# Two of the V tile's eight side taps, premultiplied by ScalarE and added by GpSimd

## The chip, the core and the metric

The kernel runs on one core of one Trainium2 chip. Its five engines have queues of their own that run in program order and meet only at semaphores: TensorE (PE, with weight loads shown as PEld), VectorE (DVE), ScalarE (ACT), GpSimd (POOL) and SyncE (SP), which here issues transfers. The metric is the device time of one execution in microseconds; several runs are given by their median.

## The reference, cut to what matters

The input is x with 8 images, 192 channels, 128 x 128 pixels, float32. Two layers follow, each x + f(groupnorm(x)). Layer 1 (Fourier-like transforms) is not touched. Layer 0 is a channel attention:

```python
b, c, h, w = x.shape
qkv = conv2d(conv2d(x, w_qkv), w_dw, groups=3 * c, pad=1)
q, k, v = jnp.split(qkv, 3, axis=1)
...
attn = jnp.einsum('bnwd,bnvd->bnwv', q, k) * temperature
attn = jax.nn.softmax(attn, axis=-1)
out = jnp.einsum('bnwv,bnvd->bnwd', attn, v)
```

Here x is already group-normalised; the first convolution is 1x1 (192 to 576 channels) and the second is depthwise 3x3, so each of the 576 channels takes nine taps: a centre and eight side taps. The heads (4 of them) attend along the image's width, over all channels and rows of a head, and a 1x1 projection is added to x.

## The kernel before, in words

Layer 0 works through the 8 images (b). An image is cut into 16 chunks (i) of 8 rows. The 576 channels lie in five tiles of 128 partitions: tiles 0 to 3 hold q and k (and the odd rest of v), tile 4, the V tile, holds most of v. The tiles are worked in three units, u = 0 (tiles 0, 1), u = 1 (tiles 2, 3) and u = 2 (tile 4).

The softmax of an image needs all its rows, so an image is worked twice: as head (convolutions, scores) and, while the next image is head, as tail (attention times v, projection, addition to x). Image 0 as head has no tail beside it; images 1 to 7 have one. After image 7 a loop of its own finishes the last tail. While image b is head, the statistics for the group normalisation of image b + 1 are taken too, except when b is 7.

Each engine has its order written out by hand, by chunk and slot (three slots to a chunk):

- PE, slot 0: `products` of the V tile into py, then for the tail four `attend` groups (the rows show 16 matmul records to a group, all into the one bank pO), the first two projections, then `consume(i, 0)` (turning a part of v, norms, scores of unit 0). Slots 1 and 2: products of units 0 and 1 of the next chunk, `consume` of unit 1, the other projections, and the turning of the V tile (`turn_v`).
- ACT, slot 0: `move_y(i, 2)` (two halo rows kept, products moved from py to y, then the centre tap: y times a weight column, written to dwo), then `move_o` of the tail: four moves from pO to o, then `squares_and_ext(i, 0)`. An attend group from the second on waits for the `move_o` of the group before it.
- DVE: the eight side taps of each tile (`depthwise`, each a scalar_tensor_tensor dwo = y * w + dwo at line 606), 16 for unit 0, 16 for unit 1, 8 for unit 2; between them the tail's additions (`add`, line 620), its statistics, and the next image's statistics (`take_stats`). The centre tap must be there first.
- POOL: issues the transfers of the next image's rows for the statistics (`load_stats`, lines 255 and 256) into one buffer pair sA, sB, each when the one before has been read.
- SP: all other loads and stores of layer 0.

The list STATS says which statistics chunks DVE takes in which chunk: the last entry of a list is taken after unit 2, those before it after unit 0.

Of the kernel before, what the change touches and what calls it, by code (L numbers as in the profile page):

```python
# [6 lines left out]
ALU = mybir.AluOpType  # L7
ACT = mybir.ActivationFunctionType
AX_X = mybir.AxisListType.X

C, H, W = 192, 128, 128
# [6 lines left out]
def at_least(eng, sem, n):  # L18

    if not (isinstance(n, int) and n <= 0):  # L20
        eng.wait_ge(sem, n)
# [19 lines left out]
R = 8  # L41
NCH = H // R
# [3 lines left out]
TILES = 5  # L46
# [3 lines left out]
LAST_ROWS = [(2, 4), (6, 3)]  # L50
NPI = TILES * (len(HEAD_ROWS) + (NCH - 1) * len(TAIL_ROWS))
TAPS = [(dh, dw) for dh in range(3) for dw in range(3) if (dh, dw) != (1, 1)]
TAP_OPS = TILES * len(TAPS)
UNIT_END = [16, 32, 40]
EXT = HC - 32
SMV, SMA, SMP = 20, 7, 2
GNV, GNA = 11, 1
# [3 lines left out]
def pieces(i):  # L61
    return HEAD_ROWS if i == 0 else LAST_ROWS if i == NCH - 1 else TAIL_ROWS


def piece(b, i, t=0, n=0):

    return b * NPI + (0 if i == 0 else TILES * (len(HEAD_ROWS) + (i - 1) * len(TAIL_ROWS))) + t * len(pieces(i)) + n
# [7 lines left out]
def layer0(nc, ctx, B, x, x1, ident, groups, w_qkv, w_dw, w_proj, temp, qk_rows, gn1):  # L75


    def sb(name, shape):
        return ctx.enter_context(nc.sbuf_tensor(name, shape, F32))

    def sem(name):
        return ctx.enter_context(nc.semaphore(name))
# [5 lines left out]
    wdw = sb("wdw", [128, TILES, 9])  # L88
# [9 lines left out]

    y = sb("y", [128, TILES, RH, W])
    zero = sb("zero", [128, W])  # L100
    dwo = sb("dwo", [128, TILES, R, W])
    sq = sb("sq", [128, PX])
    vT = sb("vT", [128, H, HEADS, HC])
# [34 lines left out]
    y_done, y_moved = sem("y_done"), sem("y_moved")  # L138
    y_kept, y_edge = sem("y_kept"), sem("y_edge")
    centre, taps = sem("centre"), sem("taps")  # L140
    sq_ready, sq_used = sem("sq_ready"), sem("sq_used")
    v_turned, v_moved = sem("v_turned"), sem("v_moved")
    av_done, o_moved = sem("av_done"), sem("o_moved")
# [8 lines left out]
    def turn(b, i, k):  # L152


        start = 2 if isinstance(b, int) and b == 0 else TURNS * b
        at = (i, k)
        later = 0 if isinstance(b, int) and b == B - 1 else (at >= (NCH - 2, 1)) + (at >= (NCH - 2, 2))
        return start + 4 * i + k + later
# [10 lines left out]
    STATS = [[0]] + [[2 * n - 1, 2 * n] for n in (1, 2)] + [[n + 2] for n in range(3, NCH - 2)] + [[], []]  # L169

    def img(t, b):
        return t[b] if isinstance(b, int) else t[bass.ds(b, 1)].rearrange("o c h w -> (o c) h w")
# [13 lines left out]
    with nc.Block() as block:  # L186
# [61 lines left out]
        @block.gpsimd  # L248
        def _(pool):
            nc.gpsimd.memset(st[:], 0.0).then_inc(cleared, 1)  # L250

            def load_stats(b, i):

                pool.wait_ge(s_used, b * NCH + i)
                pool.dma_start(sA[:], img(x, b)[0:CA, R * i:R * i + R, :]).then_inc(s_in, 16)
                pool.dma_start(sB[:], img(x, b)[CA:C, R * i:R * i + R, :]).then_inc(s_in, 16)

            if B > 1:
                with pool.Fori(1, B) as b:
                    for i in range(NCH):  # L260
                        load_stats(b, i)

        @block.tensor
        def _(pe):
# [17 lines left out]
            def consume(b, i, u):  # L282

                g = b * NCH + i
                pe.wait_ge(taps, g * TAP_OPS + UNIT_END[u])
                if u == 2:
# [145 lines left out]
        def _(act):  # L432
# [14 lines left out]
            def move_y(b, i, u):  # L447

                g = b * NCH + i

                at_least(act, taps, (g - 1) * TAP_OPS + UNIT_END[u])
                for t in UNITS[u]:

                    if i == 0:
                        act.activation(y[:, t, 0, :], zero[:], ACT.Copy).then_inc(y_kept, 1)
                    else:
                        act.activation(y[:, t, 0:2, :], y[:, t, R:R + 2, :], ACT.Copy).then_inc(y_kept, 1)

                act.wait_ge(y_kept, g * TILES + UNITS[u][-1] + 1)
                if i == NCH - 1:  # L460
                    for t in UNITS[u]:
                        act.activation(y[:, t, R + 1, :], zero[:], ACT.Copy).then_inc(y_edge, 1)
                for t in UNITS[u]:
                    for n, (r0, k) in enumerate(pieces(i)):
                        act.wait_ge(y_done, piece(b, i, t, n) + 1)
                        act.activation(y[:, t, r0:r0 + k, :], py[piece(0, i, t, n) % 2][:, 0:k * W],  # L466
                                       ACT.Copy).then_inc(y_moved, 1)

                if u < 2:
                    at_least(act, sq_used, (g - 1) * 4 + 2 * u + 2)  # L470
                else:
                    at_least(act, v_turned, turn(b, i - 1, 3) + 1 if i else turn(b - 1, NCH - 1, 3) + 1)
                if i == NCH - 1:
                    act.wait_ge(y_edge, b * TILES + UNITS[u][-1] + 1)
                for t in UNITS[u]:
                    act.wait_ge(y_moved, piece(b, i, t, len(pieces(i))))
                    act.activation(dwo[:, t], y[:, t, 1:R + 1, :], ACT.Copy, scale=wdw[:, t, 4:5]).then_inc(centre, 1)  # L477

            def move_ext(b, i, u):
                act.wait_ge(v_turned, turn(b, i, u) + 1)  # L480
                act.activation(vT[:, R * i:R * i + R, 2 * u:2 * u + 2, 32:HC],
                               pV[:, 0:R * 2 * EXT].rearrange("p (r a c) -> p r a c", r=R, a=2), ACT.Copy).then_inc(v_moved, 1)
# [36 lines left out]
            def squares_and_ext(b, i, u):  # L519
                g = b * NCH + i  # L520
                act.wait_ge(taps, g * TAP_OPS + UNIT_END[u])
                for k, t in enumerate(UNITS[u]):
# [6 lines left out]
            def body(head, tail, nxt):  # L529
                for i in range(NCH):  # L530
                    for u in range(3):
                        if u == 0:
                            move_y(head, i, 2)
                        elif i + 1 < NCH:
                            move_y(head, i + 1, u - 1)
                        elif nxt is not None:
                            move_y(nxt, 0, u - 1)
                        if i == NCH - 2 and u and nxt is not None:
                            move_sum(u - 1, group_turn(head, u - 1, False))
                            if u == 2:  # L540
                                group_root(group_turn(head, 1, False), g0_a)
                        if tail is not None and u == 0:
                            move_o(tail, i, 0)
                            move_o(tail, i, 1)
                        if u < 2:
                            squares_and_ext(head, i, u)
                        else:
                            move_v(head, i, 0)
                            move_v(head, i, 1)
                        if u == 0:  # L550
                            if i + 1 < NCH:
                                normalise(head, i + 1)
                            elif nxt is not None:
                                normalise(nxt, 0)
# [24 lines left out]
        def _(dve):  # L579
# [15 lines left out]
            def depthwise(b, i, u):  # L595
                g = b * NCH + i
                dve.wait_ge(centre, g * TILES + UNITS[u][-1] + 1)
                n = g * TAP_OPS + (UNIT_END[u - 1] if u else 0)
                for k, (dh, dw) in enumerate(TAPS):
                    lo, hi = max(1 - dw, 0), min(W + 1 - dw, W)  # L600
                    for j, t in enumerate(UNITS[u]):
                        if k:

                            dve.wait_ge(taps, n - len(UNITS[u]) + 1)
                        out = dwo[:, t, :, lo:hi]
                        dve.scalar_tensor_tensor(out=out, in0=y[:, t, dh:dh + R, lo + dw - 1:hi + dw - 1],  # L606
                                                 scalar=wdw[:, t, 3 * dh + dw:3 * dh + dw + 1], in1=out, op0=ALU.mult,
                                                 op1=ALU.add).then_inc(taps, 1)
                        n = n + 1
# [1088 lines left out]
def conv_preact(nc, B, x, out, w0, w1):  # L1698

    x1 = nc.dram_tensor("x1", [B, C, H, W], F32).ap()  # L1700
    with ExitStack() as outer:
        gn1 = outer.enter_context(nc.sbuf_tensor("gn1", [128, B, 4], F32))
        with ExitStack() as ctx:
            layer0(nc, ctx, B, x, x1, gn1=gn1, **w0)
        layer1(nc, B, x1, gn1, w0["ident"], w1, out)
# [23 lines left out]
```

## Time and profile before

| what | value |
|---|---|
| time, median of 3 runs | 10318.33 us (10301.06 to 10323.38) |
| profiled execution, span | 10318.7 us |
| busy in the span: PE, DVE, ACT, POOL | 84%, 82%, 39%, 4% |
| DVE taps (line 606) | 5120 instructions, 6194.6 us |
| mean granted TensorE clock | 0.898 |

Layer 0 fills the first 7500 us or so, layer 1 the rest. Busy shares of the whole span are means over both. Times in the rows are counted from the span's start. A wait row says which instruction of an engine stood idle, and which other instruction released it. Matmul ends are modelled, and the granted clock is 1.00 at TensorE's upper level (2.4 GHz) and 0.50 at its lower one (1.2 GHz).

### The profile page before, as it was taken

How to read it: one execution, taken by the hardware profiler on the slowest of the kernel's cores; microseconds unless marked ns; L12 is line 12 of the kernel's file. 1: busy time of each engine (PE TensorE's matmuls, PEld its weight loads, DVE VectorE, ACT ScalarE, POOL GpSimd, SP SyncE). 2: the span in 40 equal slices, each digit the busy share in tenths (PEclk: the TensorE clock that was granted, in tenths of full speed). 3: DMA queues.
4: the chain of work that ended last, by engine and by line, in shares of the span. 5: the costliest groups of instructions: out<-in, count | busy, mean ns of one | idle time of the engine just before them, and what ended most of it. 6: DMA issues, size and time to landing. Idle time of an engine off the chain costs nothing. (4 is left out here: it accounts for less than half of the span.)

```text
span 10318.7 us, 119659 instructions
## 1 busy us (share of the span) xinstructions
PE 8717.2 (84%) x42548; PEld 4273.0 (41%) x42548; DVE 8482.6 (82%) x7837; ACT 4023.5 (39%) x5909; POOL 375.5 (4%) x662
## 2 busy tenths in 40 slices
PE   6988889888888888888888888888888884878776
PEld 3444444444444444444444444444443332447422
DVE  7998999899899989998998999899934655643344
ACT  2443444344344434443443444344337774223100
POOL 0000000000000000000000000000001222000000
PEclk9887999899999989998998999899986666989888
DMA  3111221121121212211221221111145553557699
GB/s 85 31 33 29 62 62 49 53 59 53 47 62 55 56 47 60 58 53 53 55 59 44 59 59 52 35 46 46 35 137 141 149 142 81 151 101 94 205 359 348
DMA packets 321954, 877.96 MB, mean 85 GB/s; under 512 B 78973, under 2 KB 139182, under 8 KB 301742
## 3 DMA queue, kind: packets, MB, share of 16 engines
q1 hardware_dynamic: 251566, 598.46, 22.1%
q0 software_dynamic: 50432, 172.27, 6.0%
q10 hardware_dynamic: 19456, 100.68, 2.4%
q8 instruction: 300, 4.92, 0.2%
q14 instruction: 200, 1.64, 0.1%
HBM read 585.75 MB, written 285.47 MB: 84 GB/s over the span
## 5 line engine op out<-in xcount | busy, mean ns | idle before, releaser
L606 DVE SCALAR_TENSOR_TENSOR dwo<-y,wdw,dwo 128x1016 f32<-128x1016 f32 (+1 forms) x5120 | 6194.6, 1269 | 92.7 <-ACT dwo L477 52.2
L466 ACT ACTIVATE y<-py 128x512 f32<-128x512 f32 (+1 forms) x1360 | 778.2, 572 | 2432.5 <-PE py L279 2432.5
L278 PE MATMUL py<-xA,wqA 128*128 128x512 f32 (+1 forms) x2720 | 1495.9, 633 | 20.9 <-issue 11.1
L279 PE MATMUL py<-xB,wqB 64*128 64x512 f32 (+1 forms) x2720 | 1503.7, 634 | 0.0
L304 PE MATMUL pS<-sq,qkmask 128*32 128x256 f32 x4096 | 1113.6, 421 | 218.1 <-ACT sq L525 218.1
L350 PE MATMUL pP<-o,wp 128*64 128x512 f32 (+1 forms) x1920 | 896.3, 610 | 84.0 <-ACT o L495 84.0
L279 PEld LDWEIGHTS py<-xB,wqB 64*128 64x128 f32 x2720 | 414.1, 191 | 996.2 <-issue 989.4
L338 PE MATMUL pO<-aT,vT 128*48 128x128 f32 x7520 | 536.5, 286 | 309.7 <-ACT o L495 309.0
L278 PEld LDWEIGHTS py<-xA,wqA 128*128 128x128 f32 x2720 | 419.5, 194 | 846.7 <-issue 818.9
L525 ACT ACTIVATE sq<-dwo 128x1024 f32<-128x1024 f32 x512 | 538.5, 1052 | 565.7 <-PE pS L304 560.4
L304 PEld LDWEIGHTS pS<-sq,qkmask 128*32 128x32 f32 x4096 | 443.7, 118 | 663.7 <-ACT sq L525 235.3
L477 ACT ACTIVATE dwo<-y,wdw 128x1024 f32<-128x1024 f32 x640 | 703.9, 1140 | 11.8
L1579 PE MATMUL pp<-ct,w2s 96*128 96x512 f32 x768 | 444.4, 740 | 222.0 <-DMA pxA<-x 220.3
L338 PEld LDWEIGHTS pO<-aT,vT 128*48 128x48 f32 x7520 | 411.0, 127 | 482.6 <-ACT o L495 398.4
L296 PEld LDWEIGHTS pV<-eye,dwo 128*128 128x128 f32 x4096 | 519.9, 203 | 190.0 <-issue 123.6
L314 PEld LDWEIGHTS pS<-dwo 64*128 64x128 f32 x8192 | 534.0, 207 | 134.1 <-issue 133.8
L314 PE MATMUL pS<-dwo 64*128 64x128 f32 x8192 | 583.1, 297 | 0.0
L296 PE MATMUL pV<-eye,dwo 128*128 128x32 f32 x4096 | 527.8, 285 | 30.0 <-DVE dwo L606 19.6
L350 PEld LDWEIGHTS pP<-o,wp 128*64 128x64 f32 (+1 forms) x1920 | 300.1, 166 | 590.6 <-issue 557.1
L1595 DVE TENSOR_TENSOR pxA<-pp,pxA 128x512 f32<-128x512 f32 x256 | 177.1, 692 | 329.1 <-PE pp L1579 329.1
L495 ACT ACTIVATE o<-pO 128x512 f32<-128x512 f32 x459 | 271.9, 592 | 438.0 <-PE pO L338 438.0
L1579 PEld LDWEIGHTS pp<-ct,w2s 96*128 96x128 f32 x768 | 176.4, 237 | 489.4 <-issue 444.2
(197 smaller groups left out, 7631.0 us busy)
## 6 DMA issues: line engine op xcount, KB each, us to landing
rA<-x_in SPq DMA_DIRECT2D x138, 512.0 KB, 5.5
x<-rA SPq DMA_DIRECT2D x128, 512.0 KB, 2.8
fxA<-x SPq DMA_DIRECT2D x128, 512.0 KB, 4.3
pxA<-x SPq DMA_DIRECT2D x64, 1024.0 KB, 27.9
out<-pxA ACTq DMA_DIRECT2D x64, 1024.0 KB, 9.6
xA<-x_in SPq DMA_DIRECT2D x112, 512.0 KB, 5.2
sA<-x_in POOLq DMA_DIRECT2D x112, 512.0 KB, 4.5
rB<-x_in SPq DMA_DIRECT2D x138, 256.0 KB, 6.1
```

The lines of the kernel that those rows point to most:

```text
L278: pe.matmul(p, wqA[:, t * 128:t * 128 + 128], xA[:, i % 2, c], start=True, stop=False)
L279: pe.matmul(p, wqB[half, t * 128:t * 128 + 128], xB[half, c], start=False, stop=True).then_inc(y_done, 1)
L296: mm = pe.matmul(pV[:, r * 2 * EXT:(r + 1) * 2 * EXT], dwo[:, tq, r, :], ext, start=(r == 0), stop=True, skip_group_check=True)
L304: mm = pe.matmul(pN[32 * j:32 * j + 32], qkmask[:], sq[:, c * 256:(c + 1) * 256], start=False, stop=(i == NCH - 1 and c == PX // 256 - 1), ...
L314: pe.matmul(pS[a][:, u * W:(u + 1) * W], dwo[64 * a:64 * a + 64, tq, r, :], dwo[64 * a:64 * a + 64, tk, r, :], start=(first and r == 0), s ...
L338: mm = pe.matmul(out[64 * a:64 * a + HC, r * W:(r + 1) * W], vT[:, R * i + 4 * j + r, 2 * p + a, :], aT[:, 2 * p + a, :], start=True, stop ...
L350: mm = pe.matmul(pP[j][0:hi - lo, :], wp[:, p, lo:hi], src[:, p, j * 512:(j + 1) * 512], start=(p == 0), stop=(p == 1))
L466: act.activation(y[:, t, r0:r0 + k, :], py[piece(0, i, t, n) % 2][:, 0:k * W], ACT.Copy).then_inc(y_moved, 1)
L477: act.activation(dwo[:, t], y[:, t, 1:R + 1, :], ACT.Copy, scale=wdw[:, t, 4:5]).then_inc(centre, 1)
L525: act.activation(sq[:], dwo[:, t].rearrange("p r w -> p (r w)"), ACT.Square).then_inc(sq_ready, 1)
L606: dve.scalar_tensor_tensor(out=out, in0=y[:, t, dh:dh + R, lo + dw - 1:hi + dw - 1], scalar=wdw[:, t, 3 * dh + dw:3 * dh + dw + 1], in1=ou ...
L1579: pe.matmul(ps[(PIECES * i + k) % BANKS][:], w[:, m, :], ct[:, s, j * 512:(j + 1) * 512], start=True, stop=True).then_inc(done, 1)
```

## The change

The V tile keeps six side taps on DVE. The two others, (0, 1) and (2, 1), which need no trimming at the image's edges, go by halves (4 rows each): ACT multiplies a half of y by the tap's weight into a new buffer `tapped`, and GpSimd adds `tapped` to dwo in place. There is one buffer, so each ACT multiplication from the second on waits for the addition before it (semaphore summed_up). DVE waits for all four additions ahead of its six taps on this tile. On GpSimd's queue the statistics loads are ordered around these additions, chunk by chunk, to match the order in which DVE reads them.

```diff
-TAP_OPS = TILES * len(TAPS)
-UNIT_END = [16, 32, 40]
+POOLED = [(0, 1), (2, 1)]
+V_TAPS = [t for t in TAPS if t not in POOLED]
+TAP_OPS = (TILES - 1) * len(TAPS) + len(V_TAPS)
+UNIT_END = [16, 32, 38]
...
+    tapped = sb("tapped", [128, R // 2, W])
...
+            def add_taps(b, i):
+
+                for n in range(4):
+                    v = dwo[:, 4, 4 * (n % 2):4 * (n % 2) + 4, :]
+                    pool.wait_ge(scaled, 4 * (b * NCH + i) + n + 1)
+                    nc.gpsimd.tensor_tensor(v, v, tapped[:], ALU.add).then_inc(summed_up, 1)
+
+            def chunks(b, nxt):
+                for i in range(NCH):
+                    if nxt is not None:
+                        for c in STATS[i][:-1]:
+                            load_stats(nxt, c)
+                    add_taps(b, i)
+                    if nxt is not None:
+                        for c in STATS[i][-1:]:
+                            load_stats(nxt, c)
+
+            chunks(0, 1 if B > 1 else None)
+            if B > 2:
+                with pool.Fori(1, B - 1) as b:
+                    chunks(b, b + 1)
             if B > 1:
-                with pool.Fori(1, B) as b:
-                    for i in range(NCH):
-                        load_stats(b, i)
+                chunks(B - 1, None)
...
                     act.activation(dwo[:, t], y[:, t, 1:R + 1, :], ACT.Copy, scale=wdw[:, t, 4:5]).then_inc(centre, 1)
+                if u == 2:
+
+                    for n in range(4):
+                        (dh, dw), r = POOLED[n // 2], 4 * (n % 2)
+                        at_least(act, summed_up, 4 * g + n)
+                        act.activation(tapped[:], y[:, 4, dh + r:dh + r + 4, :], ACT.Copy,
+                                       scale=wdw[:, 4, 3 * dh + dw:3 * dh + dw + 1]).then_inc(scaled, 1)
...
                 n = g * TAP_OPS + (UNIT_END[u - 1] if u else 0)
-                for k, (dh, dw) in enumerate(TAPS):
+                if u == 2:
+                    dve.wait_ge(summed_up, 4 * g + 4)
+                for k, (dh, dw) in enumerate(V_TAPS if u == 2 else TAPS):
```

## Rows read from the trace of the kernel before

**Rows 1.** The page: span, and busy time of each engine.

```profile
span 10318.7 us, 119659 instructions
PE 8717.2 (84%) x42548; PEld 4273.0 (41%) x42548; DVE 8482.6 (82%) x7837; ACT 4023.5 (39%) x5909; POOL 375.5 (4%) x662
```

**Rows 2.** Stretches of images 0, 2, 7: length, busy by engine, granted clock, DMA.

```profile
414.50:820.90 406.40, 362.57 (x1410) 170.17 (x1409) 404.41 (x353) 167.41 (x240) 8.65 (x16) 0.82 0.11 31
2112.60:2668.40 555.80, 495.27 (x2559) 236.57 (x2557) 553.30 (x521) 232.98 (x340) 10.82 (x20) 0.98 0.20 57
6800.40:7356.80 556.40, 496.01 (x2560) 236.87 (x2560) 531.04 (x480) 232.99 (x341) 0.00 (x0) 0.98 0.15 43
```

**Rows 3.** Waits of PE, 2200 to 6200 us: total, times, longest.

```profile
PE pO L338 <- ACT o L495: 186.6, 204, 1.4
...
PE pV L296 <- DVE dwo L606: 1.8, 2, 1.3
```

**Rows 4.** Timeline of DVE, one chunk of image 2: start, length, instruction.

```profile
2223.78 19.10 DVE L606 SCALAR_TENSOR_TENSOR dwo<-y,wdw,dwo 128x1016 f32<-128x1016 f32 x16
...
2246.38 19.10 DVE L606 SCALAR_TENSOR_TENSOR dwo<-y,wdw,dwo 128x1016 f32<-128x1016 f32 x16
...
2266.60 10.46 DVE L606 SCALAR_TENSOR_TENSOR dwo<-y,wdw,dwo 128x1016 f32<-128x1016 f32 x8
2276.98 0.69 DVE L591 BATCH_NORM_STATS2 bn<-sA 128x6 f32<-128x512 f32 x1
```

**Rows 5.** Timeline of PE in the same chunk: attend groups and the idle time before each.

```profile
2242.67 1.08 PE L338 MATMUL pO<-aT,vT 128*48 128x128 f32 x16
2245.16 1.08 PE L338 MATMUL pO<-aT,vT 128*48 128x128 f32 x16 [1.40 <-ACT o L495]
2246.93 1.08 PE L338 MATMUL pO<-aT,vT 128*48 128x128 f32 x16 [0.70 <-ACT o L495]
```

**Rows 6.** Timeline of ACT in the same chunk: centre tap and moves out of pO.

```profile
2243.47 1.15 ACT L477 ACTIVATE dwo<-y,wdw 128x1024 f32<-128x1024 f32 x1
2244.53 0.58 ACT L495 ACTIVATE o<-pO 128x512 f32<-128x512 f32 x1
2246.28 0.60 ACT L495 ACTIVATE o<-pO 128x512 f32<-128x512 f32 x1 [1.18 <-PE pO L338]
```

**Rows 7.** Groups by line, ACT, 1000 to 6200 us: busy, mean ns, idle before.

```profile
L477 ACT ACTIVATE dwo<-y,wdw 128x1024 f32<-128x1024 f32 x447 | 491.6, 1140 | 8.3
...
L457 ACT ACTIVATE y<-y 128x256 f32<-128x256 f32 x420 | 153.7, 404 | 1.1
```

**Rows 8.** Groups by line, DVE and POOL, whole span.

```profile
L606 DVE SCALAR_TENSOR_TENSOR dwo<-y,wdw,dwo 128x1016 f32<-128x1016 f32 x3840 | 4680.7, 1266 | 83.6 <-ACT dwo L477 52.2 <-issue 8.6
...
L620 DVE TENSOR_TENSOR rA<-pP,rA 128x512 f32<-128x512 f32 x256 | 165.0, 678 | 61.4 <-PE pP L350 61.4
...
L1210 POOL MEMSET in<- 128x2340 f32 x1 | 2.0, 2047 | 3.5 <-POOLq L880 3.5
```

**Rows 9.** Timeline, end of DVE's statistics and POOL's next transfers.

```profile
2223.19 0.67 DVE L592 BATCH_NORM_STATS2 bn<-sB 64x6 f32<-64x512 f32 x1
...
2224.50 0.56 POOL L255 DMA_DIRECT2D sA<-x_in  x1 [54.37 <-DVE bn L592]
...
2225.09 0.53 POOL L256 DMA_DIRECT2D sB<-x_in  x1
```

**Rows 10.** Timeline of PE in image 0: a stop in the turning of V.

```profile
577.67 1.12 PE L324 MATMUL pV<-eye,dwo 128*128 128x128 f32 x4 [2.65 <-ACT vT L486]
```

**Rows 11.** Stretches of image 0 (columns as in rows 2): after that stop, another stop, after it.

```profile
577.70:594.30 16.60, 16.60 (x46) 8.21 (x48) 16.60 (x16) 5.23 (x8) 0.00 (x0) 0.51 0.17 47
681.90:687.70 5.80, 0.15 (x1) 0.00 (x0) 5.80 (x6) 1.75 (x2) 0.00 (x0) 0.86 0.48 136
687.70:696.40 8.70, 8.67 (x38) 6.30 (x40) 8.70 (x8) 2.90 (x4) 0.00 (x0) 0.50 0.00 0
```

**Rows 12.** Timeline of image 0: ACT's square and PE's norms.

```profile
588.28 1.04 ACT L525 ACTIVATE sq<-dwo 128x1024 f32<-128x1024 f32 x1
...
589.98 3.62 PE L304 MATMUL pS<-sq,qkmask 128*32 128x256 f32 x8
```

More of the change, by code:

```diff
@@ L140, in layer0 @@
     centre, taps = sem("centre"), sem("taps")
+    scaled, summed_up = sem("scaled"), sem("summed_up")
     sq_ready, sq_used = sem("sq_ready"), sem("sq_used")
```

## The prediction

> **What bounds the kernel now.** I read the page's busy line first. VectorE (DVE) is busy 8482.6 us and TensorE (PE) 8717.2 us of the 10318.7 us span, so neither share names the limit [rows 1]. The change lies in layer 0, so I then took stretches of equal work there: eight chunks inside image 0, which has no previous image to finish; ten chunks inside image 2, which has; and ten chunks inside image 7, where no statistics of a next image are taken [rows 2]. In image 2 a chunk takes 55.58 us and DVE is busy 99.6% of it, as if DVE were the limit. Image 7 is the test that this trace holds for free: DVE has 22.3 us less to do over ten chunks (531.0 against 553.3 us), PE and ScalarE (ACT) have the same work (496.0 and 233.0 us), and the time is the same, 556.4 against 555.8 us. So DVE work taken out of a chunk comes back as DVE idle time: with a tail, PE's loop takes 55.6 us whatever DVE does.
>
> The waits say the same. In 2200 to 6200 us PE waited 186.6 us for ACT's moves out of pO, and only 1.8 us for DVE's taps [rows 3]. PE's loop is therefore its matmuls plus its hand-overs with ACT, and DVE runs just in front of it.
>
> **Where the stop will be.** DVE's chunk is 16 taps, adds and statistics of the tail, 16 taps, adds, the V tile's 8 taps, statistics [rows 4]. On PE a chunk's first slot is products of the V tile, four attend groups, two projections, then consume. All four attend groups write the one bank pO, so each waits until ACT has moved the group before it: 1.40 us before the second group, 0.70 before the third [rows 5]. ACT is why the first of these is longer: the first group ended at 2243.75 (2242.67 + 1.08), but ACT was still on the V tile's centre tap and began the move at 2244.53; the second group started at 2245.16, 0.05 us after that move ended [rows 6]. So at this one place ACT is later than PE, and whatever ACT does between the centre tap and the first move_o delays PE by its whole length. The new loop stands exactly there: move_y(head, i, 2) comes directly ahead of move_o(tail, i, 0).
>
> **What the change removes.** Two of the V tile's eight taps per chunk: 10.46 us for eight is 1.31 us each [rows 4], 2.6 us a chunk, 335 us over 128 chunks of DVE time. By image 7 this gives nothing in the 112 chunks with a tail. In image 0 it can give up to 16 x 2.6 = 42 us.
>
> **What it adds on the path.** ACT premultiplies four half tiles into the single buffer tapped, and from the second on waits until GpSimd (Pool) has added the one before. Thus four ACT passes and three Pool adds stand in series in front of move_o; the fourth add runs beside it.
> - ACT, 128x512 from SBUF to SBUF: 0.40 us for 256 columns and 1.14 for 1024 [rows 7], so between them 0.65 us; the 512-column move at 0.60 is the lower bound [rows 6]. Four: 2.6 us (2.4).
> - Pool add, 128x512 with two inputs: Pool does no arithmetic in this trace. Lower bound: DVE's add of this shape, 0.68 us. Pool's one long row is a memset, 2.05 us for 2340 columns, or 0.45 us for 512 [rows 8]; at that rate two reads and a write make 1.34 us, which I take, as it is Pool's own. Upper: one DVE tap in flight ahead of each, 1.27 us [rows 8], so 2.61 us. Three: 4.0 us (2.0 to 7.8).
> - Hand-overs: ACT to PE 0.05 us, as above. DVE's statistics ended at 2223.86 and Pool's next transfer began at 2224.50, 0.64 us later [rows 9]. Three from Pool at 0.05 and three to Pool at 0.35, halfway: 1.2 us (0.3 to 2.1).
>
> Together T = 7.8 us a chunk (4.7 to 12.5).
>
> By the Trainium skill, page "GPSIMD Engine Reference", section "Performance versus the Vector engine", a two-input add on GpSimd takes 4497 ns for 2048 columns; a quarter of it, 1.12 us, is an estimate from that page, would make T 7.1 us, and no run here shows it.
>
> **The clock.** PE now stands still 1.40 + 7.8 = 9.2 us each chunk at that place. In image 0 a 2.65 us stop was followed by 16.6 us at a granted clock of 0.51 (1.2 GHz of 2.4), and a stop of 5.65 us (5.80 less 0.15 busy) by 8.70 us at 0.50, with PE busy throughout [rows 10, 11]. At half clock that costs 8.1 and 4.35 us of work. Now the interior of image 2 runs at 0.98 [rows 2], so there is something to lose. I take 4.35 us, from the stop nearest in length; bounds 0 and 8.1.
>
> So a chunk with a tail grows by 7.8 + 4.35 = 12.15 us, 112 of them by 1361 us.
>
> **Image 0.** There is no move_o there; the delay falls on the squares. ACT's square started at 588.28, right after the centre tap, ended at 589.32, and PE's norms began at 589.98 [rows 12]: 0.7 us of room, so PE stops for T - 0.7 = 7.1 us. The clock there is already 0.82 [rows 2] and I add nothing for it: 16 x 7.1 = 114 us (bounds -42 if the stop fits where PE waits for DVE, +190).
>
> **Costed at nothing.** The fourth add and DVE's new wait summed_up: the first half of the V tile's taps starts 22 us after the centre tap ended (2266.60 against 2244.62 [rows 4, 6]); T + 1.7 us fits, and without that cover DVE would wait some 9.5 us. Behind that wait on DVE stand the V taps, statistics and next chunk's taps. The reordered loads: a single load (two issues, about 1.1 us of Pool) now goes out after the adds. It was issued 0.7 us into the chunk [rows 9, 4], will be about 21 + 9.5 us in, and its reader starts at 53.2 us; double loads keep their first one ahead of the adds, as DVE reads it after the first 16 taps. Without this cover each chunk would wait for the landing. SP's queue is not touched. The fewer taps shift only the semaphore counts. Layer 1 is unchanged.
>
> **Sum.** 10318.7 + 1361 + 114 = 11,794 us. The span equals the median of the runs shown (10318.33) to 0.4 us, so no correction is due. All low bounds give 10318.7 + 112 x 4.7 - 42 = 10,803; all high ones 10318.7 + 112 x 20.6 + 190 = 12,816.
>
> **Rivals.**
> 1. Same stop, but the clock stays up: 10318.7 + 112 x 7.8 + 114 = 11,306 us. For it: attend's present pauses of 0.7 and 1.4 us leave the clock at 0.98. Against: single stops of 2.65 and 5.65 us did not [rows 10, 11].
> 2. DVE and Pool shut each other out. Pool's adds fall into DVE's second run of 16 taps, and each must wait for a tap in flight: T = 12.5, time 10318.7 + 112 x 16.85 + 190 = 12,396 us. DVE is also held up by four adds of 1.34 us, more than the 2.6 us it is spared, but at 58 us a chunk it would stay below PE's 68. Stronger still, Pool gets in only when the run of 19.1 us is over [rows 4]: 10318.7 + 112 x (7.8 + 19.1 + 4.35) + 114 = 13,933 us. The page "SBUF — State Buffer" of the Trainium skill, section "SBUF: two separate sides", states such an exclusive lock between GpSimd and a DVE instruction with two SBUF inputs, which a tap is. No row of this trace has both at once, hence its chance is moderate.
> 3. Faster: DVE sets the pace and PE's lag absorbs the stop. All 335 us would come back: 9,984 us. It decides if T is below the room between PE and ACT at the first move_o. That room is -0.78 us, and image 7 speaks against it too. What speaks for it is DVE's 99.6%.
> 4. No change: ACT's stop fills with work that PE could do meanwhile. PE takes its instructions in order, so I see no place for this: 10,319 us.
>
> **Numbers.** Forecast 0.54; rival 1 0.20; rival 2 0.15 and its stronger form 0.04; rival 3 0.05; rival 4 0.02. A measurement of this kernel can tell about 0.2% from no change. Faster 0.05, same 0.02, slower 0.93. The range 10,950 to 12,600 us takes in the forecast, rival 1, rival 2's weaker form and most of the unknown costs; left out are rivals 3 and 4, the strong lock, and the two ends of the bounds, about 2 in 10.
>
> **What would show it.** Right: the wait of attend's second group for ACT grows from 1.4 to some 9 us in 112 chunks; ten chunks in image 2 take some 675 us; the granted clock there falls from 0.98 to about 0.92; DVE idles some 13 us a chunk, mainly for PE's projection or ACT's centre tap; the image 7 stretch grows as much as image 2's. Wrong: taps longer than 1.27 us during the adds or Pool adds spread over several us (rival 2); the clock unchanged (rival 1); DVE still above 99% busy in image 2 with a shorter chunk (rival 3).

## The result, and the profile after

The changed kernel takes 13423.37 us (median of 4 runs, 13410.82 to 13427.34) against 10320.85 us before: 1.3005 times as long, 95% interval 1.2976 to 1.3034. The forecast was slower, at 11,794 us with a range to 12,600; it is slower, by 3,103 us instead of 1,475, and outside the range.

The page of the changed kernel, span and busy time by engine:

```profile
span 13425.1 us, 120779 instructions
PE 9299.6 (69%) x42548; PEld 4631.4 (34%) x42548; DVE 8220.4 (61%) x7581; ACT 4375.8 (33%) x6421; POOL 2682.2 (20%) x1174
```

DVE has 262 us less to do than in [rows 1], and its share falls to 61%, because everything waits longer. Stretches of the changed kernel: nine chunks of image 0, ten of image 2, ten of image 7 (columns as in [rows 2]):

```profile
366.70:950.20 583.50, 403.84 (x1584) 187.95 (x1584) 434.22 (x378) 212.24 (x307) 133.43 (x54) 0.75 0.08 25
2850.60:3669.80 819.20, 555.10 (x2560) 273.09 (x2560) 532.18 (x500) 260.72 (x381) 195.46 (x60) 0.77 0.13 39
9592.00:10411.20 819.20, 555.23 (x2560) 273.23 (x2560) 508.42 (x461) 260.75 (x381) 185.15 (x40) 0.77 0.10 29
```

Images 2 and 7 again take the same time although DVE's work differs: 81.92 us a chunk against 55.6 [rows 2], 26.3 us more. 112 such chunks make 2,950 us. Image 0 takes 64.8 us a chunk against 50.8, which makes 224 us over 16. That is 3,170 us by inner chunks; the spans differ by 3,106, since the step from one image to the next grows less (images 1 to 6 grew by 408 to 413 us each, where 16 inner chunks would make 421).

One chunk of image 2 shows where it goes. Timeline of the changed kernel, all engines, as start, length, instruction and the idle time before it:

```profile
3038.93 19.10 DVE L638 SCALAR_TENSOR_TENSOR dwo<-y,wdw,dwo 128x1016 f32<-128x1016 f32 x16
...
3041.79 1.08 PE L361 MATMUL pO<-aT,vT 128*48 128x128 f32 x16
...
3043.64 0.71 ACT L506 ACTIVATE tapped<-y,wdw 128x512 f32<-128x512 f32 x1
...
3044.43 14.72 POOL L267 TENSOR_TENSOR dwo<-dwo,tapped 128x512 f32<-128x512 f32 x1 [59.88 <-ACT tapped L506]
3059.18 0.72 ACT L506 ACTIVATE tapped<-y,wdw 128x512 f32<-128x512 f32 x1 [14.84 <-POOL dwo L267]
3059.98 1.26 POOL L267 TENSOR_TENSOR dwo<-dwo,tapped 128x512 f32<-128x512 f32 x1 [0.83 <-ACT tapped L506]
...
3064.00 0.58 ACT L525 ACTIVATE o<-pO 128x512 f32<-128x512 f32 x1
...
3064.63 1.95 PE L361 MATMUL pO<-aT,vT 128*48 128x128 f32 x16 [21.76 <-ACT o L525]
...
3076.18 0.69 DVE L652 TENSOR_TENSOR rA<-pP,rA 128x512 f32<-128x512 f32 x1 [18.15 <-PE pP L373]
...
3077.69 1.87 PE L319 MATMUL pV<-eye,dwo 128*128 128x32 f32 x16
```

Read it from GpSimd. The first addition of the chunk begins in DVE's train of 16 taps and lasts 14.72 us; the train ends at 3058.03, and the addition ends 1.12 us behind it. In nearly all of the 128 chunks the first addition ends that much behind the train, however long the train is: in the first chunk of image 2 DVE runs 32 taps without a gap, and the addition lasts 26.01 us and again ends 1.12 us behind them.

```profile
2523.43 38.15 DVE L638 SCALAR_TENSOR_TENSOR dwo<-y,wdw,dwo 128x1016 f32<-128x1016 f32 x32
...
2536.69 26.01 POOL L267 TENSOR_TENSOR dwo<-dwo,tapped 128x512 f32<-128x512 f32 x1 [93.82 <-ACT tapped L506]
```

The other three additions of a chunk meet no tap and last 1.26 us each. Until 3064 ACT stands in its four passes, and PE's second attend group waits 21.76 us for it where [rows 5] had 1.40. DVE in turn stands 18.15 us for PE's projection.

From the second group to consume PE takes 13.06 us (3064.63 to 3077.69), 4.13 us more than the 8.93 of before, which ran from 2245.16 [rows 5] to this row of the kernel before:

```profile
2254.09 1.87 PE L296 MATMUL pV<-eye,dwo 128*128 128x32 f32 x16
```

The changed kernel's groups take 1.95 instead of 1.08 us. The granted clock over that piece and the next one says why:

```profile
3064.50:3079.00 14.50, 12.21 (x69) 8.09 (x69) 1.80 (x3) 2.81 (x5) 1.97 (x3) 0.61 0.19 55
3079.00:3096.00 17.00, 16.57 (x86) 8.13 (x85) 9.53 (x10) 8.62 (x12) 0.00 (x0) 1.00 0.00 0
```

### The profile page after: what moved, and what is told of

It is laid out like the page before. It is cut to its first block and busy times, and to the rows that moved or that the text cites. A ratio compares the mean times of both kernels' runs of the same rounds, so it can differ in the third digit from the quotient of the medians.

```text
span 13425.1 us, 120779 instructions
## 1 busy us (share of the span) xinstructions
PE 9299.6 (69%) x42548; PEld 4631.4 (34%) x42548; DVE 8220.4 (61%) x7581; ACT 4375.8 (33%) x6421; POOL 2682.2 (20%) x1174
## 5 line engine op out<-in xcount | busy, mean ns | idle before, releaser
L638 DVE SCALAR_TENSOR_TENSOR dwo<-y,wdw,dwo 128x1016 f32<-128x1016 f32 (+1 forms) x4864 | 5886.6, 1273 | 1096.8 <-ACT dwo L500 960.2
L267 POOL TENSOR_TENSOR dwo<-dwo,tapped 128x512 f32<-128x512 f32 x512 | 2310.4, 4513 | 7816.8 <-ACT tapped L506 7816.8
L361 PE MATMUL pO<-aT,vT 128*48 128x128 f32 x7520 | 809.5, 384 | 2613.6 <-ACT o L525 2612.8
L361 PEld LDWEIGHTS pO<-aT,vT 128*48 128x48 f32 x7520 | 625.0, 176 | 2828.0 <-ACT o L525 2738.5
L327 PE MATMUL pS<-sq,qkmask 128*32 128x256 f32 x4096 | 1205.5, 447 | 449.2 <-ACT sq L555 449.2
L652 DVE TENSOR_TENSOR rA<-pP,rA 128x512 f32<-128x512 f32 x256 | 176.4, 691 | 2103.9 <-PE pP L373 2103.9
L373 PE MATMUL pP<-o,wp 128*64 128x512 f32 (+1 forms) x1920 | 1066.3, 707 | 84.1 <-ACT o L525 84.1
L506 ACT ACTIVATE tapped<-y,wdw 128x512 f32<-128x512 f32 x512 | 367.3, 717 | 2191.1 <-POOL dwo L267 2191.1
L337 PEld LDWEIGHTS pS<-dwo 64*128 64x128 f32 x8192 | 587.3, 225 | 153.3 <-issue 153.0
L373 PEld LDWEIGHTS pP<-o,wp 128*64 128x64 f32 (+1 forms) x1920 | 370.0, 205 | 708.4 <-issue 670.9
```

What stands on the lines that cost most here:

```text
L267: nc.gpsimd.tensor_tensor(v, v, tapped[:], ALU.add).then_inc(summed_up, 1)
L327: mm = pe.matmul(pN[32 * j:32 * j + 32], qkmask[:], sq[:, c * 256:(c + 1) * 256], start=False, stop=(i == NCH - 1 and c == PX // 256 - 1), ...
L337: pe.matmul(pS[a][:, u * W:(u + 1) * W], dwo[64 * a:64 * a + 64, tq, r, :], dwo[64 * a:64 * a + 64, tk, r, :], start=(first and r == 0), s ...
L361: mm = pe.matmul(out[64 * a:64 * a + HC, r * W:(r + 1) * W], vT[:, R * i + 4 * j + r, 2 * p + a, :], aT[:, 2 * p + a, :], start=True, stop ...
L373: mm = pe.matmul(pP[j][0:hi - lo, :], wp[:, p, lo:hi], src[:, p, j * 512:(j + 1) * 512], start=(p == 0), stop=(p == 1))
```

## The experiments

Theory A: GpSimd's addition cannot get in while DVE runs a train of taps. As its buffer is single and ACT's queue is in order, ACT stands for it, PE stands for ACT's move out of pO, and TensorE's clock drops after the stop. Theory B: the first addition of a chunk is slow by itself, whatever DVE does, for instance as a start-up behind GpSimd's transfers.

**DVE held while the additions run (e1).**

```diff
-                if u == 2:
+                if u == 1:
                     dve.wait_ge(summed_up, 4 * g + 4)
```

> The one edit: DVE waits for the four additions ahead of unit 1's 16 taps instead of ahead of unit 2's. Theory A (shut out): GpSimd's first addition of a chunk takes 14.7 to 16.3 us because it cannot get in while DVE runs its train of 16 taps, and ACT, and behind it PE, stand for it. With DVE held the first addition should take 1.26 us like the other three, ACT's series falls from 22.0 to about 7.0 us, and an inner chunk from 81.9 to about 55.6 + 7.0 + 4.4 = 67 us, although a wait was moved earlier on DVE: in all 11,500 to 11,800 us. Theory B (start-up): the first addition of each chunk is slow by itself, whatever DVE does, for instance because GpSimd issued transfers before it. Then it still takes 10 to 16 us, DVE waits for it too, and the time is 13,400 us or more.

Measured: 11796.52 us, 1.1423 times the kernel before (1.1398 to 1.1448). A wait moved to an earlier place on the engine that was 99.6% busy before the change took 1,627 us off the changed kernel. GpSimd's timeline, PE's second group, and ten chunks of image 7 in this kernel:

```profile
2864.64 1.26 POOL L267 TENSOR_TENSOR dwo<-dwo,tapped 128x512 f32<-128x512 f32 x1 [59.68 <-ACT tapped L506]
2866.72 1.26 POOL L267 TENSOR_TENSOR dwo<-dwo,tapped 128x512 f32<-128x512 f32 x1 [0.83 <-ACT tapped L506]
...
8517.02 1.95 PE L361 MATMUL pO<-aT,vT 128*48 128x128 f32 x16 [8.30 <-ACT o L525]
```

```profile
8140.10:8822.80 682.70, 553.28 (x2560) 266.08 (x2560) 506.71 (x460) 260.94 (x381) 50.52 (x40) 0.85 0.12 35
```

The first addition now takes 1.26 us behind the same pause, so theory B falls. ACT's series alone is 8.30 - 1.40 = 6.9 us.

**No tap standing ready (e4).**

```diff
-                        if k:
+                        if k or (u == 1 and j):
 
-                            dve.wait_ge(taps, n - len(UNITS[u]) + 1)
+                            dve.wait_ge(taps, n if u == 1 else n - len(UNITS[u]) + 1)
```

> In unit 1 the taps go tile by tile, and each waits for the one before it, so that no tap stands ready while another runs (unit 2's taps do this already, at 1.31 us each instead of 1.19: 1.8 us more of DVE time a chunk). Theory A as a matter of who stands ready first: GpSimd gets in behind the tap in flight, the first addition takes 1.3 to 2.6 us, some taps are held up by about 1 us, ACT's series is 8 to 10 us and an inner chunk 68 to 70 us, 11,700 to 12,100 us in all. If DVE keeps GpSimd out for the length of the train in any case: the first addition takes 16 us or more, 13,400 us or more in all. Theory B: 13,400 us, the first addition as long as now.

Every tap of unit 1 now waits for the one before it; the two tiles still take turns. Measured: 11866.5 us, ratio 1.1484 (1.1453 to 1.1514). GpSimd in one chunk, and DVE's train there:

```profile
3065.89 2.13 POOL L267 TENSOR_TENSOR dwo<-dwo,tapped 128x512 f32<-128x512 f32 x1 [60.28 <-ACT tapped L506]
3068.86 1.36 POOL L267 TENSOR_TENSOR dwo<-dwo,tapped 128x512 f32<-128x512 f32 x1 [0.83 <-ACT tapped L506]
...
3060.39 24.50 DVE L638 SCALAR_TENSOR_TENSOR dwo<-y,wdw,dwo 128x1016 f32<-128x1016 f32 x16
```

All additions stand inside the train (3060.39 to 3084.89) and none waits more than one tap. So DVE does not keep GpSimd out for as long as it is busy; it does where the next tap stands ready. In the ordinary train the next tap starts before the one ahead has ended: 16 taps of 1.27 us in 19.10 us, 1.19 us apart. Each addition now costs DVE instead: the longest tap of these ten chunks was 2167 ns against 1280 in the changed kernel.

**GpSimd with one input (e8), and with none (e9).**

```diff
-                    nc.gpsimd.tensor_tensor(v, v, tapped[:], ALU.add).then_inc(summed_up, 1)
+                    apart(pool, gone)
+                    nc.gpsimd.tensor_copy(v, tapped[:]).then_inc(summed_up, 1)
...
+                    nc.gpsimd.memset(v, 0.0).then_inc(summed_up, 1)
```

The first is e8, the second e9, each in place of the addition. The memset was first put on record as e3, with 11,200 to 11,600 us; that run left no result, and e9 repeats it.

> The change with GpSimd copying the premultiplied half over the V tile instead of adding it (the V tile loses its centre tap and one of the two taps): one SBUF input instead of two, one write, the same waits. If GpSimd is shut out because its two inputs meet DVE's two, the first copy is as short as the others, ACT's series is 5 to 7 us and the time 11,300 to 11,800 us. If any read of SBUF is shut out, as the Trainium skill's page SBUF, State Buffer, section SBUF: two separate sides, states, the first copy still ends about a us behind the train of taps: 13,000 to 13,450 us.

> The change with GpSimd's additions replaced by memsets of the same halves of the V tile to zero, with the same waits (each wait on an instruction of its own): the V tile loses its centre tap and both taps. A write, and no read of SBUF. By the Trainium skill's page SBUF, State Buffer, section SBUF: two separate sides, only operations of GpSimd that read SBUF and DVE's with two SBUF inputs exclude each other: every memset about 0.5 us, ACT's series 5 to 6 us, an inner chunk 65 to 67 us, 11,200 to 11,700 us in all. If a write alone is shut out as well, the first memset ends behind the train as the copy did: 13,000 to 13,400 us.

Measured: the copy 13224.81 us, ratio 1.282 (1.2772 to 1.2869); the memset 11526.33 us, ratio 1.1159 (1.1123 to 1.1196). Copy, and DVE's train around it:

```profile
2913.27 19.10 DVE L640 SCALAR_TENSOR_TENSOR dwo<-y,wdw,dwo 128x1016 f32<-128x1016 f32 x16
...
2918.86 14.00 POOL L269 COPY dwo<-tapped 128x512 f32<-128x512 f32 x1 [60.24 <-ACT tapped L508]
2933.77 0.62 POOL L269 COPY dwo<-tapped 128x512 f32<-128x512 f32 x1 [0.92 <-ACT tapped L508]
```

Memset, and DVE's train around it:

```profile
2460.76 19.10 DVE L640 SCALAR_TENSOR_TENSOR dwo<-y,wdw,dwo 128x1016 f32<-128x1016 f32 x16
...
2466.33 0.52 POOL L269 MEMSET dwo<- 128x512 f32 x1 [60.73 <-ACT tapped L508]
2467.76 0.52 POOL L269 MEMSET dwo<- 128x512 f32 x1 [0.91 <-ACT tapped L508]
```

One read from SBUF is enough to be shut out: the copy ends 0.49 us behind the train (2932.86 against 2932.37). A write alone passes through the train at full speed, and DVE's train is no longer for it. The Trainium skill's page "SBUF — State Buffer", section "SBUF: two separate sides", says that a DVE instruction with two SBUF inputs and a GpSimd operation that reads SBUF exclude each other, and that one which only writes is not concerned; the runs agree (14.00 us for the copy, 0.52 for the memset). That section of the Trainium skill names DVE's two-port modes as a second case, so the "only" in e9's expectation holds for instructions with two SBUF inputs alone. By the same section of the Trainium skill the lock is held for one instruction, which would make the wait one tap of 1.27 us; the 14.72 and 14.00 us measured differ from it and decide: GpSimd waited for the rest of the train, more than eleven taps.

**A short stop at the same place (e5).** One tap instead of two and two buffers instead of one (POOLED = [(2, 1)]; the statistics' second buffer moved to free partitions of another tensor to make room). The plainer test, both taps with four buffers (e2, 10,650 to 11,150 us expected), did not fit: 8192 bytes a partition of SBUF were needed where 7552 were left. The edit of e5:

```diff
-                        at_least(act, summed_up, 4 * g + n)
-                        act.activation(tapped[:], y[:, 4, dh + r:dh + r + 4, :], ACT.Copy,
+                        at_least(act, summed_up, 2 * (g - 1) + n + 1)
+                        act.activation(tapped[:, n], y[:, 4, dh + r:dh + r + 4, :], ACT.Copy,
```

> The change with one tap instead of two and two buffers instead of one, at the change's own place on ACT's queue: two ACT passes of 0.72 us stand ahead of the first move out of pO and wait for no addition of the same chunk. Theory A (the length of ACT's stop is the loss): the stop of PE grows from 1.40 to 2.8 us, a chunk is 57.0 us if the clock stays up and up to 61.4 if it drops as in the change, although the first addition is shut out by the train as before: 10,480 to 10,970 us. If the loss came from the additions shut out, or from DVE's wait for them, it would be about as large as in the change less a few us a chunk: 12,500 us or more.

Measured: 10923.62 us, ratio 1.0587 (1.0555 to 1.0618), at the upper end of theory A's span. The first addition is shut out as long as in the changed kernel (14.7 us), but only DVE's V taps stand for it, about 1.1 us a chunk. PE's second and third group and ten chunks of image 7:

```profile
7431.95 1.08 PE L362 MATMUL pO<-aT,vT 128*48 128x128 f32 x16 [2.62 <-ACT o L526]
7433.73 1.95 PE L362 MATMUL pO<-aT,vT 128*48 128x128 f32 x16 [0.70 <-ACT o L526]
```

```profile
7340.70:7955.10 614.40, 541.77 (x2560) 258.90 (x2560) 520.43 (x470) 245.24 (x361) 159.59 (x20) 0.89 0.13 39
```

The same for e9:

```profile
7980.12 1.95 PE L363 MATMUL pO<-aT,vT 128*48 128x128 f32 x16 [6.31 <-ACT o L527]
...
7879.70:8545.30 665.60, 556.07 (x2560) 270.18 (x2560) 507.98 (x460) 260.72 (x382) 20.97 (x40) 0.85 0.12 36
```

With this, four sizes of one stop stand side by side, all in ten chunks of image 7, with the wait of PE's second attend group for ACT. "Rest" is the growth of the chunk over 55.64 us less the growth of the wait over 1.40. "PE busier" is the growth of PE's busy time per chunk over the 49.60 us of before [rows 2].

| kernel | wait, us | chunk, us | rest, us | PE busier, us | granted clock |
|---|---|---|---|---|---|
| before | 1.40 | 55.64 | | | 0.98 |
| e5 | 2.62 | 61.44 | 4.6 | 4.6 | 0.89 |
| e9 | 6.31 | 66.56 | 6.0 | 6.0 | 0.85 |
| e1 | 8.30 | 68.27 | 5.7 | 5.7 | 0.85 |
| the change | 21.76 | 81.92 | 5.9 | 5.9 | 0.77 |

The chunk grows by the stop, microsecond for microsecond, and by 4.6 to 6.0 us beside it; from 6.31 us on this second part does not grow with the stop. It is all PE's own: the same 2560 matmuls take longer, at a lower granted clock. Of the 5.9 us in the changed kernel 4.1 lie in the attend groups and projections shown above. The other 1.8 lie in the norms and scores, where a second slow stretch follows PE's 1.80 us wait for ACT's square. Both in ten chunks of image 7, the kernel before first:

```profile
L304 PE MATMUL pS<-sq,qkmask 128*32 128x256 f32 x320 | 82.4, 404 | 18.0 <-ACT sq L525 18.0
L314 PE MATMUL pS<-dwo 64*128 64x128 f32 x640 | 44.4, 293 | 0.0
```

```profile
L327 PE MATMUL pS<-sq,qkmask 128*32 128x256 f32 x320 | 93.6, 445 | 18.0 <-ACT sq L555 18.0
L337 PE MATMUL pS<-dwo 64*128 64x128 f32 x640 | 51.1, 321 | 0.0
```

**ACT's order alone (e6), and the version that follows (e7, e10).** In e6 the kernel before gets no GpSimd work; only the centre taps go behind what PE waits for:

```diff
+                            if u == 2 or (u == 0 and tail is None):
+                                centre_y(*mine)
...
                         if tail is not None and u == 0:
                             move_o(tail, i, 0)
                             move_o(tail, i, 1)
+                            centre_y(*mine)
                         if u < 2:
-                            squares_and_ext(head, i, u)
+                            squares_and_ext(head, i, u, mine if u == 1 and mine[0] is not None else None)
```

> The kernel before with ACT's order alone changed, no GpSimd arithmetic: the V tile's centre tap goes behind the four moves out of pO, and the next chunk's two centre taps go behind the first square of unit 1. Both stand where PE waits for ACT now (1.40 and 1.80 us). If PE's loop and DVE are two limits of the same height, PE's loop falls to about 53 us, image 2's chunk stays at 55.6 us with DVE at 99.6%, image 7's chunk falls from 55.6 to 53.2 to 54.5 us: 10,260 to 10,330 us in all. If PE's loop were the only limit, image 2's chunk would fall too, to about 53 us and 10,050 us in all. If neither counts, 10,319 us.

Measured: 10254.79 us, ratio 0.9937 (0.9914 to 0.9959), 5 us below the first range. Image 2 and image 7 in this kernel:

```profile
2110.40:2666.20 555.80, 508.05 (x2561) 241.98 (x2560) 553.31 (x521) 234.59 (x340) 10.87 (x20) 0.96 0.20 57
6745.80:7277.90 532.10, 494.57 (x2565) 234.78 (x2564) 529.61 (x481) 233.64 (x340) 0.00 (x0) 0.99 0.16 45
```

Image 2 keeps its 55.58 us, image 7 falls to 53.21 and DVE is busy 99.5% there. So the kernel before has two limits of one height: PE's loop with ACT, and DVE. Shortening one alone gives nothing where the other stands.

e7 shortens both: e6's order, e5's single tap with its multiplications behind the moves, and DVE's last statistics of a chunk put between unit 1 and unit 2. GpSimd issues all loads of a chunk ahead of its additions.

> The version the reasons point to: ACT's order as in e6_act_order; one tap of the V tile instead of two on GpSimd, with two buffers so that ACT waits for no addition of its own chunk, and the multiplications behind the moves out of pO; on DVE the chunk's last statistics go between unit 1 and unit 2, so that about 3.6 us without a tap lie there for the two additions (1.26 us each); the statistics' second buffer shares partitions with another to make room. DVE's chunk should be 54.3 to 54.8 us instead of 55.6, PE's loop about 53: 10,130 to 10,240 us in all, faster by 1 to 2%. If the additions still find no room (they end with unit 2's taps held for more than 1.3 us), no gain: 10,300 us or more.

Measured: 10267.32 us, ratio 0.9955 (0.994 to 0.9971), a miss: no better than e6. With PE earlier the additions came at the head of the train in about half of the chunks, where they get in and hold taps up; in the others they came later and were shut out. DVE's train and GpSimd's two additions in two neighbouring chunks:

```profile
2179.29 21.14 DVE L647 SCALAR_TENSOR_TENSOR dwo<-y,wdw,dwo 128x1016 f32<-128x1016 f32 x16
...
2180.18 3.72 POOL L268 TENSOR_TENSOR dwo<-dwo,tapped 128x512 f32<-128x512 f32 x2 [30.85 <-ACT tapped L507]
...
2236.07 19.10 DVE L647 SCALAR_TENSOR_TENSOR dwo<-y,wdw,dwo 128x1016 f32<-128x1016 f32 x16
...
2238.11 19.42 POOL L268 TENSOR_TENSOR dwo<-dwo,tapped 128x512 f32<-128x512 f32 x2 [32.01 <-ACT tapped L507]
```

In the first chunk 2.04 us more for the train than 19.10 ate the 1.31 us of the tap, and the chunk took 56.78 us. In the second the train kept its length, nobody waited for the additions, and the chunk took 54.72 us, up to the next train's start at 2290.79. Of the 96 trains of images 1 to 6 52 were lengthened. It depends on when the first addition comes: in the inner chunks (i = 1 to 13) of images 1 to 7 all 42 that began at most 0.92 us behind the train's start got in, and all 49 that began 1.29 us or more behind it waited for its end; the second tap starts 1.19 us behind the first. e10 adds the wait that keeps them out of the train:

```diff
+                    if n == 0:
+                        pool.wait_ge(taps, (b * NCH + i) * TAP_OPS + UNIT_END[1])
                     pool.wait_ge(scaled, 2 * (b * NCH + i) + n + 1)
```

> e7_all_moved with one more wait: GpSimd's first addition of a chunk waits until unit 1's train of taps is done, so that both additions run in the about 3.6 us without a tap behind it (the tail's addition, then the statistics). In e7_all_moved the additions came into the head of the train and held two taps for 1.0 us each. Both additions should take 1.26 us, no tap more than 1.3 us, unit 1's train 19.1 us; image 2's chunk 55.58 - 1.31 + 0.4 (statistics from the other partitions) = 54.7 us, up to 55.2 if the second addition ends behind the statistics: 10,150 to 10,230 us in all. If it brings nothing against e6_act_order, 10,255 us or more.

Measured: 10163.79 us, ratio 0.9838 (0.9811 to 0.9865), faster than both kernels of this case. Train, additions and statistics, and image 2:

```profile
2103.08 19.11 DVE L649 SCALAR_TENSOR_TENSOR dwo<-y,wdw,dwo 128x1016 f32<-128x1016 f32 x16
...
2122.10 1.28 DVE L663 TENSOR_TENSOR rA<-pP,rA 128x512 f32<-128x512 f32 x2
2122.36 2.49 POOL L270 TENSOR_TENSOR dwo<-dwo,tapped 128x512 f32<-128x512 f32 x2 [49.24 <-DVE dwo L649]
2123.30 0.68 DVE L632 BATCH_NORM_STATS2 bn<-sA 128x6 f32<-128x512 f32 x1
...
2125.41 0.69 DVE L633 BATCH_NORM_STATS2 bn<-rB 64x6 f32<-64x512 f32 x1
2126.12 10.35 DVE L649 SCALAR_TENSOR_TENSOR dwo<-y,wdw,dwo 128x1016 f32<-128x1016 f32 x8
```

```profile
2080.50:2627.80 547.30, 503.95 (x2563) 238.75 (x2562) 544.45 (x511) 247.56 (x361) 34.80 (x38) 0.97 0.20 57
```

Both additions lie where DVE adds from PSUM and takes statistics, the train has its old length, and a chunk takes 54.73 us. DVE is busy without a gap there too, but with instructions that have one SBUF input, and the two additions take no longer than free ones (2.49 us together). This speaks for the taps' two SBUF inputs as DVE's part in the shut-out; no run changed the inputs of the taps alone.

## Why the prediction was wrong in size

**The step that failed** is the price of the addition in T: "Upper: one DVE tap in flight ahead of each, 1.27 us, so 2.61 us." The first addition of a chunk waits for all taps left of the train, and lasts 14.72 us in most chunks. T was forecast at 7.8 us (at most 12.5) and is 20.4 (21.76 - 1.40). Without the shut-out it is 6.9 us, as e1 shows; the other 13.5 us are one addition's wait. 12.6 us too little over 112 chunks are 1,410 of the 1,631 us that the forecast missed. The clock adds some 170 (5.9 for 4.35 us a chunk) and image 0 110; the step between images takes some 60 back.

The mechanism was written down, as the stronger form of rival 2 ("Pool gets in only when the run of 19.1 us is over"), with 13,933 us and a chance of 0.04. It was the right one; it charged a whole train where the addition comes some 5.5 us into it. Its chance was too low, and a row had spoken for it: 16 taps of 1.27 us within 19.10 us [rows 4, 8] mean that a next tap always stands ready. The wait of one tap that I took as the bound supposes that GpSimd is served in its turn, for which there was no row. Rival 2's weaker form fell: in the inner chunks of the changed kernel no tap is held up (longest 1280 ns).

**What held.** DVE's saved time came to nothing with a tail: image 2 and 7 still agree, and e6 shows the two equal limits directly. The place of the stop was right, and it costs PE its whole length (the table). The ACT passes took 0.72 us instead of 0.65, the free addition 1.26 instead of 1.34; together with cheaper hand-overs the series is 6.9 instead of 7.8 us. The clock's price, 4.35 us from the stop nearest in length, was near: 4.13 us at that place, 5.9 with the rest. That is luck in part: the stop became 21.76 us instead of 9.2, and the price turned out not to grow with it. Rival 1 fell: even e5's stop of 2.62 us lowers the clock to 0.89. Rivals 3 and 4 fell with the result.

**Image 0** was forecast at 114 us and grew by 224: the first addition meets a train there too (8 to 11 us in its chunks), so the same term was too small. DVE's new wait for the additions, costed at nothing by a cover that was read in a chunk with a tail, did bind in image 0: some 7.5 us in 14 of its 16 chunks. It set no pace even there, as DVE then stood another 8.33 us for ACT's centre tap, behind PE's stop of 17.79 us:

```profile
542.10 3.62 PE L327 MATMUL pS<-sq,qkmask 128*32 128x256 f32 x8 [17.79 <-ACT sq L555]
542.55 7.84 DVE L638 SCALAR_TENSOR_TENSOR dwo<-y,wdw,dwo 128x1016 f32<-128x1016 f32 x6 [7.51 <-POOL dwo L267]
...
561.09 29.83 DVE L638 SCALAR_TENSOR_TENSOR dwo<-y,wdw,dwo 128x1016 f32<-128x1016 f32 x25 [8.33 <-ACT dwo L500]
```

With a tail unit 2 waits for PE's projection first, and neither that wait nor the reordered loads cost anything that shows.

## What to carry to other kernels

Before work is moved to GpSimd beside a saturated DVE, look at DVE's instructions there: if they read two inputs from SBUF and start before the one ahead has ended, a GpSimd operation that reads SBUF and comes after the train's second tap has started waits until the train is over, and one that comes earlier gets in and lengthens the train. So place its work where DVE does something else, and let nobody on the critical path wait for it. Test whether the "busy" engine is the only limit with a stretch where it has less to do: if the time stays, a second limit of the same height stands behind it, and it must be shortened first or with it. A stop of 2.6 us or more on PE's path cost its own length here and 4.6 to 6.0 us of slower matmuls besides.

## What the runs showed of the hardware

- A GpSimd operation that reads SBUF is shut out by a train of two-input DVE taps until its end: it lasts 14.7 us in most chunks (addition; 26.0 us behind 32 taps) and 14.0 us (copy of one input), while its own work is 1.26 and 0.62 us; a memset without inputs passes in 0.52 us. So the engines meet not only at semaphores, as the description of the kernel has it: none lies between these taps and the addition.
- The order is not fixed: an addition that comes at the head of a train (at most 0.92 us behind its start) gets in and holds taps for about 1 us each (e7), and so do additions between taps that wait for each other (e4). Who stands ready first seems to decide; that is read from these runs, not tried apart from them.
- After a stop of 2.62 to 21.76 us at the same place PE's matmuls took 4.6 to 6.0 us a chunk longer at a lower granted clock; from a stop of 6.31 us on this price did not grow.
- Statistics read from the upper 64 partitions between ones read from the lower ran 0.70 us apart instead of 0.60 (e10 and e7), 0.4 us a chunk.
